# A graph layer and a mixture-of-experts FFN on eight cores: ReLU of the second FFN layer moved to ScalarE, attention dot products of three groups moved to TensorE

## The edit

W2 is loaded in the order in which L2 uses it; e2_cols, e2_turn, e2, c_row and the tiles behind them go. ACT takes each L2 result out of PSUM with scale, shift and ReLU in one instruction into a new tile h2_relu (four buffers), and DVE multiplies that by the routing weight. L2 waits for ACT's read of its bank, no longer for DVE's. For groups 0 to 2 the token factor comes from PE: four transposes of x (fx_turn), a copy by ACT (fx), and four matmuls of one column with the vector W a (fdot); group 3 stays on DVE. The bank of the residual's turn, the loads' order and all four engine orders are new. `BIAS_ON_PE` is empty, so the stages bias1 and bias2 do not occur.

```diff
-            sp.dma_start(flat(e2t), e2t_in).then_inc(s.e2t_landed, 16)
+            sp.dma_start(flat(e1t), e1t_in).then_inc(s.e1_landed, 16)
+            sp.dma_start(flat(e2), e2_in).then_inc(s.e2_landed, 16)
+            sp.dma_start(tok_in[2][:, :], tok[2]).then_inc(s.tok2_landed, 16)
             sp.dma_start(flat(eo), eo_in).then_inc(s.eo_landed, 16)
-            sp.dma_start(flat(e1t), e1t_in).then_inc(s.e1_landed, 16)
-            sp.dma_start(tok_in[2][:, :], tok[2]).then_inc(s.tok2_landed, 16)
             sp.dma_start(tok_in[3][:, :], tok[3]).then_inc(s.tok3_landed, 16)
...
+                if name == "fx_turn":
...
+                    for b in range(GB):
+                        mm = pe.transpose(bank("a", g)[:, b * P:(b + 1) * P], x[g][:, b, :], ident[:, :])
+                    mm.then_inc(s.fx_turned, 1)
+                if name == "fdot":
+                    pe.wait_ge(s.w_ready, 1)
+                    pe.wait_ge(s.fx_ready, g + 1)
+                    for b in range(GB):
+                        mm = pe.matmul(bank("a", g)[:, b:b + 1], fx[g % 2][:, b * P:(b + 1) * P], wa_col, start=True, stop=True)
+                    mm.then_inc(s.fdot_done, 1)
...
-                    pe.matmul(bank("c", g)[:, 0:C], c_row[:, :], rw_t[g][:, :], start=True, stop=True).then_inc(s.y_bias_done, 1)
+                    pe.matmul(bank("c", g)[:, 0:C], bo_row, rw_t[g][:, :], start=True, stop=True).then_inc(s.y_bias_done, 1)
...
-                if name == "c_row":
...
-                        mm = pe.matmul(C_PSUM, t2_diag[:, e, :], eo[:, e, :], start=(e == 0), stop=(e == NE - 1))
-                    mm.then_inc(s.c_done, 1)
-                if name == "e2_turn":
...
-                        mm = pe.transpose(E2_PSUM[:, e, :], e2t[:, e, :], ident[:, :])
-                    mm.then_inc(s.e2_turned, 1)
...
                     if i >= 2:
-                        pe.wait_ge(s.h2_ready, i - 1)
+                        pe.wait_ge(s.h2_relu_ready, i - 1)
                     pe.wait_ge(s.h1_ready, i + 1)
                     pe.matmul(Z2[:, i % 2, :], e2[:, e, :], h1[d][:, :], start=True, stop=True).then_inc(s.z2_done, 1)
...
+                if name == "fx":
...
+                    act.activation(fx[g % 2][:, :], bank("a", g)[:, :], ACT.Copy).then_inc(s.fx_ready, 1)
...
+                if name == "h2_relu":
+                    e = i % NE
+                    act.wait_ge(s.z2_done, i + 1)
+                    if i >= RELU_DEPTH:
+                        act.wait_ge(s.h2_ready, i - RELU_DEPTH + 1)
+                    act.activation(h2_relu[i % RELU_DEPTH][:, :], Z2[:, i % 2, :], ACT.Relu, bias=t_col[:, 1, e:e + 1],
+                                   scale=s_col[:, 1, e:e + 1]).then_inc(s.h2_relu_ready, 1)
...
+                if name == "fleaky":
+                    dve.wait_ge(s.fdot_done, g + 1)
+                    dve.tensor_copy(dots[g][:, :], bank("a", g)[:, 0:GB]).then_inc(s.dots_ready, 1)
...
-                    dve.wait_ge(s.z2_done, i + 1)
+                    dve.wait_ge(s.h2_relu_ready, i + 1)
...
-                    dve.scalar_tensor_tensor(by_batch(h2[d]), Z2[:, i % 2, :].rearrange("p (b q) -> p b q", q=C),
-                                             neg_t2[:, e:e + 1],
-                                             route[g % 2][:, e, :].unsqueeze(1).broadcast_to([P, NB, C]),
-                                             ALU.max, ALU.mult).then_inc(s.h2_ready, 1)
+                    dve.tensor_tensor(by_batch(h2[d]), by_batch(h2_relu[i % RELU_DEPTH]),
+                                      route[g % 2][:, e, :].unsqueeze(1).broadcast_to([P, NB, C]), ALU.mult
+                                      ).then_inc(s.h2_ready, 1)
...
-    warm.7 wprep warm.29 e2_turn.0 warm.2 turn.0 warm.7 mix.0 c_row.0 warm.4 mlp1.0 c_row.1 warm.4 turn.1 mlp2.0
-    zmix.0 e2_turn.1 zmlp.0 mix.1 c_row.2 c_row.3 mlp1.1 turn.2 warm.1 e1_turn.0 zmix.1 mix.2 x1_turn.0 mlp2.1
-    e1_turn.1 zmix.2 x_turn.0 mlp1.2 zmlp.1 L1.0 router.0 L1.1 mlp2.2 L1.2 L2.0 rw_turn.0 L1.3 L1.4 route.0 L2.1
...
+    warm.5 wprep fx_turn.0 warm.4 fdot.0 warm.8 fx_turn.1 warm.10 turn.0 fdot.1 wprep2 fx_turn.2 mix.0 fdot.2 mlp1.0
+    zmix.0 warm.6 mlp2.0 turn.1 warm.4 turn.2 zmlp.0 mix.1 mix.2 e1_turn.0 mlp1.1 zmix.1 e1_turn.1 mlp1.2 mlp2.1
+    zmix.2 x_turn.0 mlp2.2 zmlp.1 L1.0 L1.1 router.0 zmlp.2 L2.0 L1.2 L2.1 rw_turn.0 L1.3 L1.4 route.0 L2.2 L1.5
...
```

More of the change, by code:

```diff
@@ L22 @@
 DEPTH = 4
+RELU_DEPTH = 4
 ALPHA = 0.2
@@ L38 @@
 RANGE_1 = 2.0 ** -5
+BIAS_ON_PE = ()
 class Signals:
@@ L47, in __init__ @@
         self.tok3_landed = new("tok3_landed")
+        self.mlp2_ready = new("mlp2_ready")
+        self.mlp2_linear = new("mlp2_linear")
         self.x1t_ready = new("x1t_ready")
-        self.y_bias_ready = new("y_bias_ready")
+        self.gained = new("gained")
         self.w_landed = new("w_landed")
@@ L52, in __init__ @@
         self.pack_landed = new("pack_landed")
-        self.e2t_landed = new("e2t_landed")
+        self.e1_landed = new("e1_landed")
+        self.e2_landed = new("e2_landed")
         self.eo_landed = new("eo_landed")
-        self.e1_landed = new("e1_landed")
         self.out_ready = new("out_ready")
@@ L59, in __init__ @@
         self.wt_centred = new("wt_centred")
+        self.w_done = new("w_done")
+        self.w_ready = new("w_ready")
         self.a_wide_ready = new("a_wide_ready")
-        self.w_done = new("w_done")
+        self.wa_done = new("wa_done")
+        self.fx_turned = new("fx_turned")
+        self.fx_ready = new("fx_ready")
+        self.fdot_done = new("fdot_done")
         self.steady_ready = new("steady_ready")
-        self.e2_ready = new("e2_ready")
         self.probs_ready = new("probs_ready")
@@ L67, in __init__ @@
         self.mix_done = new("mix_done")
+        self.rows_landed = new("rows_landed")
+        self.ones_ready = new("ones_ready")
         self.mix_ready = new("mix_ready")
@@ L85, in __init__ @@
         self.route_done = new("route_done")
-        self.c_ready = new("c_ready")
         self.route_ready = new("route_ready")
         self.y_bias_done = new("y_bias_done")
-        self.gained = new("gained")
+        self.y_bias_ready = new("y_bias_ready")
         self.x1_ready = new("x1_ready")
         self.x1_turned = new("x1_turned")
[L92 to L96, removed]
+        self.wa_ready = new("wa_ready")
         self.e1_scaled = new("e1_scaled")
@@ L103, in __init__ @@
         self.z1_done = new("z1_done")
-        self.mlp2_linear = new("mlp2_linear")
+        self.h2_relu_ready = new("h2_relu_ready")
+        self.z2_done = new("z2_done")
         self.h2_ready = new("h2_ready")
-        self.z2_done = new("z2_done")
         self.y_done = new("y_done")
-        self.rows_landed = new("rows_landed")
         self.top_done = new("top_done")
@@ L119, in __init__ @@
         self.w_sum = new("w_sum")
-        self.consts_ready = new("consts_ready")
         self.w_mean = new("w_mean")
@@ L127, in __init__ @@
         self.factor_leaky = new("factor_leaky")
+        self.dots_ready = new("dots_ready")
         self.rstd_a_done = new("rstd_a_done")
@@ L158, in __init__, with build @@
         self.ident_zero = new("ident_zero")
-        self.same_zero = new("same_zero")
+        self.consts_ready = new("consts_ready")
         self.halves_zero = new("halves_zero")
-def build(nc, tok, pack, rows, e1t_in, e2t_in, eo_in, out):
+def build(nc, tok, pack, rows, e1t_in, e2_in, eo_in, out):
     with ExitStack() as ctx:
@@ L212, in build @@
         a_wide = sb("a_wide", [P, P])
-        w_ready_sb = sb("w_ready_sb", [P, 3 * P])
-        wa_wide, w_c, ww1 = (w_ready_sb[:, i * P:(i + 1) * P] for i in range(3))
+        wa_wide = sb("wa_wide", [P, P])
+        w_ready_sb = sb("w_ready_sb", [P, 2 * P + 1])
+        w_c, ww1, wa_col = w_ready_sb[:, 0:P], w_ready_sb[:, P:2 * P], w_ready_sb[:, 2 * P:]
         var_col = sb("var_col", [P, 2, NE])
@@ L231, in build @@
         shift = sbs(G, "shift", [P, GB])
-        xw = sbs(2, "xw", [P, GB, P])
+        xw = sb("xw", [P, GB, P])
+        fx = sbs(2, "fx", [P, N])
+        dots = sbs(G, "dots", [P, GB])
         xb = sbs(G, "xb", [P, GB, P])
@@ L264, in build @@
         h1 = sbs(DEPTH, "h1", [P, N])
+        h2_relu = sbs(RELU_DEPTH, "h2_relu", [P, N])
         h2 = sbs(DEPTH, "h2", [P, N])
@@ L272, in build @@
                 ("z", 0): F[1], ("z", 1): Y, ("z", 2): F[1], ("z", 3): F[1],
[L273 to L278, removed]
+                ("c", 0): F[0], ("c", 1): F[2], ("c", 2): F[2], ("c", 3): F[0]}
+        MLP2_READ = [(s.mlp2_ready, g + 1) if g in BIAS_ON_PE
+                     else (s.mlp2_linear, sum(k not in BIAS_ON_PE for k in range(g + 1))) for g in range(G)]
+        FREE = {("c", 0): MLP2_READ[0], ("a", 3): (s.x1t_ready, 1), ("c", 3): MLP2_READ[3],
+                ("c", 1): MLP2_READ[1], ("c", 2): (s.x1t_ready, 2),
+                ("z", 2): (s.gained, 1), ("z", 3): (s.gained, 3)}
```

(139 more changed lines are left out.)

67 lines of the change are left out of this document (18 added, 49 removed).

## What the kernel has to compute

```python
# graph layer on x = layernorm(x), chunks of 64 positions
Wh = h @ W
e = leaky(Whc @ a, 0.2)                                # one factor per token
scores = softmax(blocks * e[..., :, None], axis=-1)    # 64x64 diagonal blocks of adj
out = einsum('bcij,bcjf->bcif', scores, Whc)
y = leaky(out @ W1 + b1, 0.01); y = leaky(y @ W2 + b2, 0.01); y = y @ W3 + b3
x = x + layernorm(y + out) * ln_g + ln_b
# FFN on x = layernorm(x): 8 experts, routed by position
w = softmax(mean(x, axis=0) @ Wr + br)
h = relu(bn1(x @ W1[e] + b1))                          # L1
h = relu(bn2(h @ W2[e] + b2))                          # L2
y = h @ Wo[e] + bo                                     # L3
x = x + sum_e w[e] * y[e]
```

## Baseline

| what | before |
|---|---|
| time, median of 3 runs | 136.71 us (136.21 to 136.75) |
| the profiled execution's own time | 136.45 us |
| span of its slowest core | 134.5 us (cores: 133.2 to 134.5) |
| PE busy | 127.3 us, 95% |
| DVE busy | 89.2 us, 66% |
| ACT busy | 59.6 us, 44% |
| POOL busy | 28.5 us, 21% |
| h2 on DVE (L775), mean of one | 749 ns, x32 |
| h1 on ACT (L570), mean of one | 774 ns, x32 |

### Profiler output for the unedited kernel

How to read it: one execution, slowest core, us unless ns; L and a number is a source line. 1 busy time by engine, 2 the same in 40 slices (tenths; PEclk the granted TensorE clock), 3 DMA queues, 4 the chain that set the end, 5 groups by cost and what they waited for, 6 DMA issues and landing times.

```text
span 134.5 us, 1767 instructions; the slowest of 8 cores (133.2 to 134.5 us)
## 1 busy us (share of the span) xinstructions
PE 127.3 (95%) x535; PEld 63.8 (47%) x535; DVE 89.2 (66%) x291; ACT 59.6 (44%) x150; POOL 28.5 (21%) x37
## 2 busy tenths in 40 slices
PE   5897996999999999999999999999999999999990
PEld 2343642868663645433445553474444444444430
DVE  4799899999899767999962167547745350544222
ACT  3122481597667755234625933605263522442200
POOL 5745760020202020930200060002200003000210
PEclk9999999999999999999999999999999999999999
DMA  4999400000000000000010000000200000020002
GB/s 99 202 297 305 169 0 0 5 2 0 0 0 0 5 0 2 0 0 0 0 74 4 0 5 0 0 0 0 78 2 0 5 0 0 2 78 0 0 0 78
DMA packets 2041, 4.75 MB, mean 35 GB/s; under 512 B 232, under 2 KB 496, under 8 KB 2032
## 3 DMA queue, kind: packets, MB, share of 16 engines
q1 hardware_dynamic: 2016, 4.64, 11.5%
q10 hardware_dynamic: 16, 0.01, 0.1%
HBM read 3.60 MB, written 1.05 MB: 35 GB/s over the span
## 4 chain that ended last, share of the span: by engine, by line
PE 81%; DMA 8%; DVE 5%; SPq 3%; issue 1%
PE Z L467 21%; PE Y L476 21%; DMA tok_in<-in_tok_dram 8%; PE Z L453 5%; PE Z L454 5%; PE Z L457 5%; PE F L374 2%; PE F L363 2%; PE F L379 2%; PE F L360 1%; PE F L418 1%; PE F L356 1%; PE F L386 1%; PE F L411 1%; PE F L404 1%; PE F L347 1%
## 5 line engine op out<-in xcount | busy, mean ns | idle before, releaser
L775 DVE SCALAR_TENSOR_TENSOR h<-Z,neg_t,route 128x512 f32<-128x512 f32 x32 | 23.8, 749 | 21.8 <-PE Z L467 16.6
L570 ACT ACTIVATE h<-Z,t_col,s1u_col 128x512 f32<-128x512 f32 x32 | 24.3, 774 | 27.0 <-PE Z L457 26.9
L467 PE MATMUL Z<-h,e 128*128 128x512 f32 x64 | 32.5, 602 | 0.0
L476 PE MATMUL Y<-h,eo 128*128 128x512 f32 x64 | 32.1, 599 | 0.0
L476 PEld LDWEIGHTS Y<-h,eo 128*128 128x128 f32 x64 | 11.5, 190 | 9.0 <-issue 7.4
L339 PE MATMUL Y<-steady 128*128 128x512 bf16 x54 | 14.2, 409 | 1.4 <-DVE steady L757 1.4
L467 PEld LDWEIGHTS Z<-h,e 128*128 128x128 f32 x64 | 11.3, 190 | 8.0 <-issue 6.0
L823 POOL TENSOR_TENSOR residual<-residual,y_bias 128x512 f32<-128x512 f32 x4 | 5.1, 1266 | 39.0 <-ACT residual L529 24.4
L453 PE MATMUL Z<-x_hi,e_hi 128*128 128x512 f16 x32 | 12.2, 380 | 0.0
L454 PE MATMUL Z<-x_hi,e_lo 128*128 128x512 f16 x32 | 12.1, 379 | 0.0
L457 PE MATMUL Z<-x_lo,e_hi 128*128 128x512 f16 x32 | 12.1, 379 | 0.0
(11 more groups left out here) (154 smaller groups left out, 177.4 us busy)
## 6 DMA issues: line engine op xcount, KB each, us to landing
tok_in<-in_tok_dram SPq DMA_DIRECT2D x3, 384.0 KB, 11.3
out_dram<-out_sb SPq DMA_DIRECT2D x4, 256.0 KB, 2.0
e2t<-in_e2t_dram SPq DMA_DIRECT2D x1, 512.0 KB, 8.6
eo<-in_eo_dram SPq DMA_DIRECT2D x1, 512.0 KB, 9.9
e1t<-in_e1t_dram SPq DMA_DIRECT2D x1, 512.0 KB, 11.1
packed<-in_pack_dram SPq DMA_DIRECT2D x1, 265.0 KB, 6.0
tok_in<-in_tok_dram SPq DMA_DIRECT2D x1, 256.0 KB, 4.0
packed<-in_pack_dram SPq DMA_DIRECT2D x1, 168.5 KB, 3.1
```

The source lines that it names most:

```text
L467: pe.matmul(Z2[:, i % 2, :], e2[:, e, :], h1[d][:, :], start=True, stop=True).then_inc(s.z2_done, 1)
L476: pe.matmul(Y[:, :], eo[:, e, :], h2[d][:, :], start=(e == 0), stop=(e == NE - 1)).then_inc(s.y_done, 1)
L570: act.activation(h1[d][:, :], Z1[:, i % 2, :], ACT.Relu, bias=t_col[:, 0, e:e + 1], scale=s1u_col[:, e:e + 1]).then_inc(s.h1_ready, 1)
L775: dve.scalar_tensor_tensor(by_batch(h2[d]), Z2[:, i % 2, :].rearrange("p (b q) -> p b q", q=C), neg_t2[:, e:e + 1], route[g % 2][:, e, :]. ...
```

## Timing with the edit

New time over old: 0.9943, so faster.

The changed kernel takes 135.97 us (median of 17 runs, 135.79 to 136.40) against 136.71 us before; the ratio is 0.9943, 95% interval 0.9923 to 0.9963. It is 0.74 us faster where 2.5 us were forecast. The profiled execution took 135.97 us, the span of its slowest core is 134.2 us.

The account below looks back on a forecast made before the run. The prediction took time as the first L1 matmul's start (38.55 us), plus TensorE's nearly gapless work behind it and a short tail. Only the earlier start counted: 136.7 - 2.5 = 134.2 us, range 132.3 to 137.3.

Parts of the forecast that it names:

- The first L1 starts some 2.5 us earlier: Before the first L1 matmul (38.55 us before): about 3 us less vector-engine work and an earlier third token load, 2.5 us gained.
- Behind the first L1 TensorE's work stays the same within half a microsecond: From the first L1 matmul on: mlp2.2 moves out, one turn of x1 in, TensorE's work unchanged within half a microsecond.
- ACT goes to about 15 us busy in 20, still short of full: From 50 to 70 us: 32 ReLUs of 0.77 us raise ACT from 8.8 to about 15 us busy, not full.
- The strongest way to the other side: Behind the first L1: ReLUs ahead of h1 on ACT stall TensorE, 0.15 us x 32 = 4.8 us, ending 139; slower 0.18.

## Review

### Why the prediction was wrong

**Main cause of the measured outcome.** The changed kernel took 135.97 us against 136.71 because on each run one to five of its eight cores end some 2 to 3 us behind the others (the late cores; 1.8 to 3.4 us in the profiled execution), which gives back most of what the change gains, as the time is that of the slowest core. On the late cores TensorE runs its first stretch at half pace until about 13 us, on the others until 6 to 8: a filler matmul of 512 columns takes 0.43 us instead of 0.22, the 1.2 GHz level instead of the 2.4 GHz one. The new order had thinned the first fillers from 7 and 29 to 5 and 4. With 7 fillers at the start again and nothing else changed, every core ran at full pace by about 7 us and the kernel took 133.46 us, 2.1% below before instead of 0.6% (the changed kernel itself was not timed again beside it; the kernel before was, at 136.5 us); so the two fillers at the very start were enough, and the 29 were not needed. With the early fillers moved back behind the first dots it took 138.55 us. W did not come later on the late cores: its preparation started at 4.08 to 4.39 us there and at 4.04 to 4.38 on the others. Why five fillers are enough on some cores and not on others, in each run on other ones, stays open.

**"The first L1 starts some 2.5 us earlier": the step that failed.** The prediction took the start of the first expert step (L1) to follow from a lighter vector engine behind an earlier third token load. It priced TensorE's work ahead of it at full pace and did not mention that the fillers were cut, so it put that at nothing. The load did come earlier: the chain of waits before ran through it until 16.05 us, and on an early core after, the turn that waited for it started at 14.21. But the chain after starts with the load of W, and on a late core it then stays on TensorE, in turns, fillers and dots from 4.39 to 17.35 us. The first L1 was at 37.1 to 38.4 us before; it came at 35.6 to 36.6 on five cores and at 38.4 to 39.0 on three, no earlier than the latest core before. Where the pace rises in time on all cores, as with seven fillers, it lies at 35.7 to 36.3 us, a mean of 36.0 against 37.8, 1.8 us earlier, and 2.1 us earlier between the latest cores. So even without late cores the term was 0.4 to 0.7 us too large. Which part of the change gives this gain (the products taken off the vector engine, the load moved ahead, the column products dropped) was not run apart.

**"Behind the first L1 TensorE's work stays the same within half a microsecond": nearly.** From the first L1 to the end took 96.1 to 96.2 us on every core before and 95.2 to 95.3 us on every core after, whatever the early pace was. The MLP stage moved out is 0.86 us and the turn of x1 moved in is 0.44, which makes 0.4 of the 0.9 us; the rest was not traced to single steps. With seven fillers this adds to the 2.1 us between the latest cores, and for that reason the 133.46 us lie below the forecast of 134.2 us.

**"ACT goes to about 15 us busy in 20, still short of full": right.** ACT had 16.4 us in the stretch from 50 to 70 us and the vector engine fell from 17.8 to 14.7. The strongest way to the other side, 0.15 us of waiting for a ReLU on ACT in each of 32 steps, did not happen: the stretch behind the first L1 got 0.9 us shorter with the ReLU on ACT.

**The range** (132.3 to 137.3 us) held the time, but by luck: it was drawn for ACT holding up TensorE, and not for eight cores that part into early and late ones.

### What to carry to other kernels

Before fillers or early matmuls are cut, read the duration of one fixed matmul (here 512 columns, 0.43 or 0.22 us) along the first 15 us on every core, not its mean and not the granted-clock column alone. Where the time is that of the slowest of eight cores, a delay that hits each core now and then is paid in nearly every run; here each of 17 runs had at least one late core. So list the spans of all cores first, and treat two clusters with a gap as the finding. Here two fillers at the start brought 2.5 us, where the whole change without them had brought 0.74.

### What was not expected of the hardware

Adding 2 fillers (0.86 us of work) to the start shortened the kernel by 2.5 us, from 135.97 to 133.46. The granted clock was listed as 1.00 in stretches in which every filler took 0.43 us, twice its later 0.22. The dots of the first group, eight matmuls in the records, took 1.71 us at half pace with one column (core 6 of the changed kernel) and 1.91 us with 128 columns (core 3 of the kernel with 128-column dots), so their width costs little time of its own. Yet it went with another moment at which the pace rose: behind 128-column dots 8 fillers took at most 2.3 us, on all eight cores, and behind one-column dots up to 3.57, in one profiled execution of each.
